# A rewritten stage between edges and nodes in a two-layer graph transformer

**Profile.** How to read it: one execution, slowest core, us unless ns; L and a number is a source line. 1 busy time by engine, 2 the same in 40 slices (tenths; PEclk the granted TensorE clock), 3 DMA queues, 4 the chain that set the end, 5 groups by cost and what they waited for, 6 DMA issues and landing times. The chain is left out here.

```text
span 7459.9 us, 76486 instructions
## 1 busy us (share of the span) xinstructions
PE 3951.7 (53%) x19279; PEld 2901.1 (39%) x19280; DVE 3710.7 (50%) x6764; ACT 1686.1 (23%) x4125; POOL 3822.9 (51%) x3959
## 2 busy tenths in 40 slices
PE   3888444544544445444388844544545544445514
PEld 1323344444444444444233334444444444444414
DVE  3544444444444544444566644444444544444447
ACT  1444111111111111111266611111111111111116
POOL 5564555555555555555133355555555555555554
PEclk8888666666666666666689966666666666666656
DMA  8989444444444444444389844444444444444421
GB/s 177 371 349 369 155 132 139 138 132 138 138 132 139 137 133 139 132 139 134 106 364 373 347 122 137 139 133 140 138 132 138 139 133 140 134 137 139 122 57 29
DMA packets 413476, 1234.48 MB, mean 165 GB/s; under 512 B 169651, under 2 KB 222903, under 8 KB 362130
## 3 DMA queue, kind: packets, MB, share of 16 engines
q0 software_dynamic: 202768, 852.28, 34.1%
q10 hardware_dynamic: 89044, 234.66, 8.8%
q1 hardware_dynamic: 121302, 144.14, 7.2%
HBM read 576.49 MB, written 726.60 MB: 175 GB/s over the span
## 5 line engine op out<-in xcount | busy, mean ns | idle before, releaser
L1154 POOL DMA_INDIRECT kv_e<-table_d,row_s x1568 | 1486.5, 948 | 1276.7 <-issue 861.5
L1154 POOL DMA_INDIRECT kv_e_<-table_d,row_s_ x1568 | 1486.5, 948 | 1273.8 <-issue 858.0
L1305 PE MATMUL qe_ps_<-q_w_,of_rank_ 128*128 (+1 forms) x3168 | 566.3, 328 | 555.5 <-issue 536.6
L1305 PE MATMUL qe_ps<-q_w,of_rank 128*128 (+1 forms) x3168 | 541.3, 322 | 424.7 <-issue 403.7
L1339 PE MATMUL sum_ps<-pv,to_rank 128*128 128x136 f32 x3136 | 627.0, 380 | 227.4 <-DVE pv L1252 226.1
L1339 PE MATMUL sum_ps_<-pv_,to_rank_ 128*128 128x136 f32 x3136 | 627.0, 380 | 226.9 <-DVE pv_ L1252 226.1
L1339 PEld LDWEIGHTS sum_ps<-pv,to_rank 128*128 128x128 f32 x3136 | 594.8, 280 | 268.7 <-issue 263.1
L1339 PEld LDWEIGHTS sum_ps_<-pv_,to_rank_ 128*128 128x128 f32 x3136 | 594.8, 281 | 268.1 <-issue 262.6
L1305 PEld LDWEIGHTS qe_ps_<-q_w_,of_rank_ 128*128 128x128 f32 x3168 | 481.4, 230 | 554.9 <-issue 551.3
L1305 PEld LDWEIGHTS qe_ps<-q_w,of_rank 128*128 128x128 f32 x3168 | 464.3, 225 | 426.7 <-issue 401.1
L1209 DVE TENSOR_TENSOR to_rank_<-fixed_ps_,local_c 128x512 f32<-128x512 f32 x396 | 254.0, 683 | 519.9 <-remote 458.5
(11 more groups left out here) (406 smaller groups left out, 6998.8 us busy)
## 6 DMA issues: line engine op xcount, KB each, us to landing
part_d<-sums ACTq DMA_DIRECT2D x105, 1088.0 KB
part_d<-sums_ ACTq DMA_DIRECT2D x98, 1088.0 KB
local_b<-local_d SPq DMA_DIRECT2D x100, 512.0 KB
local_b_<-local_d SPq DMA_DIRECT2D x100, 512.0 KB
kv_e<-table_d,row_s POOLq DMA_INDIRECT x1568
kv_e_<-table_d,row_s_ POOLq DMA_INDIRECT x1568
q_w<-q_d SPq DMA_DIRECT2D x100, 64.0 KB
q_w_<-q_d SPq DMA_DIRECT2D x100, 64.0 KB
```

The source lines that it names most:

```text
L1154: pool.indirect_dma_start(out=kv_e[:, b, t, :], out_offset=None, in_=table_d, in_offset=bass.IndirectOffsetOnAxis(ap=row_s[:, b, t:t + 1], ...
L1305: last = pe.matmul(qe_ps[:, t * D:(t + 1) * D], of_rank[:, b, t, :], rows, start=True, stop=True)
```

**Timings so far.**

| | us |
|---|---|
| median of 3 runs (least and most) | 7460.75 (7452.71, 7463.87) |
| profiled execution | 7461.75 |
| its span | 7459.9 |

**Reference program.**

```
def gt_layer(x, ntype, etype, src, dst, ...):
    k, q, v = (typed_linear(x, ntype, W).reshape(n, H, HS) for W in (Wk, Wq, Wv))
    kT = einsum('nhd,htdo->nhto', k, Watt);  vT = einsum('nhd,htdo->nhto', v, Wmsg)
    kw = kT[src, :, etype];  m = vT[src, :, etype]
    a = einsum('ehd,ehd->eh', kw, q[dst]) * pri[:, etype].T / SQRT_D
    att = edge_softmax(a, dst, n)
    hag = segment_sum((m * att[:, :, None]).reshape(-1, H * HS), dst, n)
    h = silu(typed_linear(hag, ntype, Wa))
    alpha = sigmoid(skip[ntype])[:, None]
    h = h * alpha + x * (1.0 - alpha)
    return layernorm(h) * g + b
h = x
for l in range(2): h = gt_layer(h, ...)
out = layernorm(x + h @ ff_w + ff_b)
```

**Change tried.** The middle stage keeps the maxima and the sums as 112 x 112 tiles (rows: 14 groups x 8 heads; columns: the 112 tiles of a group). DVE scans all groups side by side; the last column of each is taken by a small product (hot_h) to 8 x 14, scanned there, and brought back by another (pick_h). The values stay in [128 x tiles], but in four pieces of up to four groups; the weight that passes on is spread over lanes by 14 products with a selecting tile (sel), which POOL makes by a count and a compare.

- The edge stage ends with SP's loads of 13 groups of first parts (part_f) and the maxima (part_m); the last group's part_f is loaded by ACT in the middle. ACT's waits for its last stores go.
- Skip weights and constant tiles (weigh_skip, lay_out_tiles) are made by DVE ahead of the edge loop, after loads by SP there.
- h_sb is scaled by ACT, slot by slot (keep_rest).
- The clear block behind the middle goes: POOL clears in the middle, and the middle's own semaphores in the next table stage. Memsets of agg, hag_t and edge_w move to POOL in the middle, and with them SP's loads of layer 1's edge weights.
- x is stored to x_d by SP ahead of the first edge loop and loaded back in the middle of layer 1; 57 gathers of x (36 there, 21 in the final stage) and DVE's memset of w_buf go.
- prep tiles, sums, parts and two of three piece buffers share one SBUF tile (arena).

```diff
@@ edges, POOL / SP / ACT
-                early = (NG - 1) * GT // CT
                 for b in range(2):
-                    pool.wait_ge(s_out[b], ONE + 16 * len(range(b, early, 2)))
+                    pool.wait_ge(s_out[b], stored + 16 * len(range(b, early, 2)))
...
+                sp.dma_start(skip_b[:], skip[l:l + 1, :].broadcast_to([P, NT])).then_inc(s_skip, 16)
+                if not l:
+                    for array, tile in ((cont_d, into_off), (single_d, pass_off)):
+                        for g in range(NG):
+                            sp.dma_start(tile[g * H:(g + 1) * H, :], array[g * GT:(g + 1) * GT].rearrange("(a n) -> a n", a=1).broadcast_to([H, GT])
+                                         ).then_inc(s_edge, 16)
+                    sp.dma_start(x_d, h_sb[:].rearrange("p k d -> p (k d)")).then_inc(s_x, 16)
                 with sp.Fori(0, NCH // 2) as i:
...
+                sp.dma_start(part_f[:, 0:NG - 1, :], first_rows[:, 0:NG - 1, :]).then_inc(s_first, 16)
+                for b in range(2):
+                    sp.wait_ge(s_endsd[b], ONE + NCH // 2 * 16)
+                sp.dma_start(part_m, max_d.rearrange("(g t h) k -> t g (h k)", t=GT, h=H)).then_inc(s_maxima, 16)
...
+                act.wait_ge(s_skip, 16)
+                act.activation(skip_b[:], skip_b[:], ACT.Exp, scale=-1.0).then_inc(s_gate, 1)
                 if not l:
                     act.wait_ge(s_blank, 1)
...
-                for b in range(2):
-                    act.wait_ge(s_out[b], ONE + NCH // 2 * 16)
-                    act.wait_ge(s_endsd[b], ONE + NCH // 2 * 16)
@@ middle, POOL
+                pool.iota(sel[:].rearrange("t g (h d) -> t g h d", h=H), [[H, NG], [1, H], [0, HS]], base=0, channel_multiplier=-1,
+                          allow_small_or_imprecise_dtypes=True).then_inc(s_sel, 1)
+                pool.wait_ge(s_sel, 1)
+                pool.tensor_scalar(sel[:], sel[:], 0.0, None, ALU.is_equal).then_inc(s_sel, 1)
+                for b in range(2):
+                    pool.wait_ge(s_out[b], stored)
                 gather_last(pool, NG - 1)
-                if l == L - 1:
-                    pool.wait_ge(s_zero, 1)
-                    pool.wait_ge(s_copy, NG)
-                    for k in range(XEARLY):
-                        gather_x(pool, w_buf[:, k * D:(k + 1) * D], k, s_x)
-                    pool.wait_ge(s_x, 16 * XEARLY)
+                if l < L - 1:
+                    pool.memset(edge_w[:], 0.0).then_inc(s_blank, 1)
+                for name in old:
+                    pool.sem_clear(sems[name])
+                up.clear(pool)
@@ middle, ACT
+                keep_rest(range(12))
+                for b in range(2):
+                    act.wait_ge(s_out[b], stored)
+                act.dma_start(part_f[:, NG - 1, :], first_rows[:, NG - 1, :]).then_inc(s_first, 16)
+                for i in range(2):
+                    act.wait_ge(s_ready, i + 1)
+                    act.activation(weight[:, 2 * i:2 * i + 2, :], weight[:, 2 * i:2 * i + 2, :], ACT.Exp).then_inc(s_exp, 1)
...
+                act.copy(across[:].rearrange("t a n -> t (a n)"), max_ps[0:GT, 0:2 * GT]).then_inc(s_rest, 1)
+                keep_rest(range(12, NS))
@@ middle, DVE (second half)
+                dve.wait_ge(s_last, l * (16 * NG) + 16 * (NG - 1))
+                for j in range(3):
+                    weigh_last(j)
+                dve.wait_ge(s_last, (l + 1) * (16 * NG))
+                dve.wait_ge(s_first, 32)
+                dve.tensor_copy(ends_c[:, 0], part_l[:, :, D:REC])
+                dve.tensor_copy(ends_c[:, 1], part_f[:, :, D:REC]).then_inc(s_sums, 1)
+                weigh_last(3)
+                dve.wait_ge(s_rest, 1)
+                weigh_first(0)
+                weigh_first(1)
+                scan_out(0)
...
@@ final stage
-                        if k + XEARLY < NS:
-                            gather_x(pool, w_buf[:, (k + XEARLY) * D:(k + XEARLY + 1) * D], k + XEARLY, s_x)
...
-            up.clear(dve)
             dve.wait_ge(s_w, 32)
```

More of the change, by code:

```diff
@@ L71 @@
 ONE = 1
+ARENA_PIECES = 2
+MID = ("skip", "gate", "edge", "const", "maxima", "first", "sel", "turn", "carry", "carried", "v", "ready", "exp", "across",
+       "spread", "spreadc", "lo", "loT", "scan", "sums", "rest", "back", "used", "end", "rec", "store", "w", "blank")
 BIG = 1.0e30
@@ L1126, in program @@
             s_win, s_fixed = sem("e_win"), sem("e_fixed")
+            s_skip, s_gate, s_edge, s_const, s_maxima, s_first = (sem("c_" + n) for n in (
+                "skip", "gate", "edge", "const", "maxima", "first"))
+            s_x = sem("x_kept")
+            stored = ONE + l * (NCH // 2 * 16)
+            early = (NG - 1) * GT // CT
             if not l:
@@ L1365, in program @@
-        with nc.Block() as block:
-            s_load, s_wide, s_turn, s_copy, s_v, s_exp, s_back, s_rec, s_out, s_w, s_skip, s_gate, s_x, s_zero = (
-                sem("c_" + n) for n in ("load", "wide", "turn", "copy", "dve", "exp", "back", "rec", "out", "w", "skip", "gate", "x", "zero"))
+        sel = sb(st, "sel", [GT, NG, P])
+        own_max = sb(st, "own_max", [GT, GT])
+        run_max = sb(st, "run_max", [GT, GT + 1])
+        top = sb(st, "top", [GT, GT])
+        weight = sb(st, "weight", [GT, 4, GT])
@@ new lines, in program @@
+        by_head = lambda a: a.rearrange("t g (h d) -> t g h d", h=H)
+        LM, PASS, INTO, FM = range(4)
+        old = [name for name in sems if name not in prep_sems | keep]
+        with nc.Block() as block:
+            (s_edge, s_maxima, s_first, s_sel, s_turn, s_carry, s_carried, s_v, s_ready, s_exp, s_across, s_spread, s_spreadc, s_lo, s_loT,
+             s_scan, s_sums, s_rest, s_back, s_used, s_end, s_rec, s_store, s_w, s_blank) = (sem("c_" + n) for n in (
+                 "edge", "maxima", "first", "sel", "turn", "carry", "carried", "v", "ready", "exp", "across", "spread", "spreadc", "lo", "loT",
+                 "scan", "sums", "rest", "back", "used", "end", "rec", "store", "w", "blank"))
+            s_out = [sem(f"e_out{b}") for b in range(2)]
+            s_x = sem("x_kept")
+            stored = ONE + (l + 1) * (NCH // 2 * 16)
+            first_rows = part_d[0:ET, :].rearrange("(g t) f -> t g f", t=GT)
+            own = lambda w: weight[:, w, :]
@@ L1420, in _, with keep_rest @@
-                for g in range(NG):
-                    act.wait_ge(s_turn, g + 1)
-                    for i, row in enumerate(turned):
-                        last = act.copy(row[:, g * GT:(g + 1) * GT], tile_ps[:, g % 2, i // 4, i % 4 * GT:(i % 4 + 1) * GT])
-                    last.then_inc(s_copy, 1)
-                for n, tile in ((5, lm), (7, through), (10, into), (11, fm)):
-                    act.wait_ge(s_v, n)
-                    act.activation(tile[:], tile[:], ACT.Exp).then_inc(s_exp, 1)
+                def keep_rest(ks):
+                    for k in ks:
+                        act.activation(h_sb[:, k, :], h_sb[:, k, :], ACT.Identity, scale=rest[:, k:k + 1], bias=nil[:, 0:1])
```

448 lines of the change are left out of this document (291 added, 157 removed).

**Estimate beforehand.** Bound taken: serial middle stages of 94.9 and 116.5 us, DVE busy two thirds. Terms -60 - 82 - 4 - 7 - 6 + 8 = -151, with the stall -177: 7461.75 to 7284.75, as median 7284 us; range 7258 to 7328.

**Effect.** The edit saved 2.2% of the run time.

The changed kernel takes 7288.46 us (median of 8 executions, 7285.31 to 7296.8), the kernel before, timed beside it, 7456.73 (8 executions, 7448.74 to 7468.24): a ratio of 0.9775, 95% interval 0.9764 to 0.9786. It is faster by 168 us. The forecast was 7284, range 7258 to 7328. The profiled executions are 7461.75 and 7284.29, their spans 7459.9 and 7282.3: 177.6 apart.

The account below looks back on a forecast made before the run.

Parts of the forecast that it names:

- The middles: Both middle stages: 34.5 us each against 94.9 in layer 0 and 116.5 in layer 1, so -60 and -82 us.
- the gather's landing: Middle stages: POOL's last gather issues 8 us after the start and lands 3.3 us later, at 11.5.
- POOL's compare: Middle stages, ahead of the last gather: between 1.8 and 8 us; at 8, both stages 4 us longer.
- SP's edge weights ahead of the store: Middle of layer 0: layer 1's edge weights queue before the store, costing 0 to 5.6 us; taken as 0.
- The Trainium skill's rule: Middles: POOL's compare could hold DVE once for its own length, 4 us a layer worse; taken as nothing.
- Next stage: Layer 0, stage after the middle: memsets have gone ahead, first gather stood 4.2 us behind the start; -4 us.
- final stage's start: Up to the first normalise: the same wait goes and a group's third gather comes 2.6 us earlier; -7 us.
- First groups: Final stage: 2 us less for each of three groups as gathers of x go; -6 us (0 to -12).
- The stall: Final stage, 34.2 us between two normalises while PE's register loads are slow; taken as gone, -26 us.
- Rival 1: Final stage: the stall stays or comes back elsewhere on the path; -151 us, 7310 in all; chance 0.25.
- The edge stage's start: Layer 0: skip load, 28 small loads and a 3.74 MB store of h_sb precede the flags; +8 us (0 to +20).
- rival 3: Edge loops: new code place lengthens each of 196 chunks; 1.4 us a chunk is +274, 7558 in all; chance 0.03.

Follow-up runs that it names:

- experiment 5: The changed kernel with the compare that makes sel moved from POOL to DVE, POOL keeping the count; 7268.31 us.
- experiment 1: The kernel before with all 57 gathers of x in the middle of layer 1 (36 before), none in the final stage; 7454.43 us.
- experiment 2: The changed kernel with 64 more small PE products (128 in the trace) at the end of the middle of layer 1; 7282.8 us.
- experiment 3: The changed kernel with the store of h_sb to DRAM behind SP's edge loop instead of ahead of it; 7277.93 us.
- experiment 4: The changed kernel with the 28 small loads ahead of the edge loop replaced by two with the same content; 7276.93 us.
- experiment 7: The changed kernel with POOL's 93 clears and its memsets in a block of their own behind the middle; 7299.95 us.

**Why the prediction was right or wrong.**

*The middles* (-60, -82) held within 2 us (-60.3, -80.7), but parts of their working were off and offset each other. Forecast too long: the memsets that follow the gather (10 us; 4.6 in layer 0). Forecast too short: the gather's landing, 3.3 us from issue to use, measured 5.6 in layer 0 and 7.5 in layer 1 (7035.35 to 7042.88). Loads of weights in the one and the load of x in the other are under way then; that they are the reason is not shown. The chain behind the landing was forecast at 17 us and took 15.6. POOL's compare, taken as 4 us between 1.8 and 8, took 4.75, the count 2.24. ACT's last scaling starts at 3599.1, 31 us after the start and 3 before the end: inside its cover, as said, with little left. SP's edge weights ahead of the store, taken as 0, held by less: their issue ends at 3596.17 and the store issues at 3596.83. In experiment 5 they are the limit.

*The Trainium skill's rule.* The prediction weighed "SBUF — State Buffer", section "Who interferes with whom", against rows in which only POOL had grown, and took nothing for it. It should have had a price: a DVE operation with two SBUF inputs met POOL's reading compare and took 1.89 us (2.07 in layer 1) instead of 0.34. A hold for the compare's whole length is not what the record shows: the operation ends at 3574.25, the compare by its recorded span at 3575.43, and between the two another operation with two SBUF inputs (L1667, 3574.78) took its usual 0.28. The 4 us a layer were too much for a further reason: the last gather's landing decided the middle, so taking the hold away brought about 1.

*Next stage* (-4) and *final stage's start* (-7) held: -4.15 and, with the middle of layer 1, -87.7 against -89. *First groups* (-6, of 0 to -12) gave -4.0.

*The stall* is the step that failed. "I take it as gone: -26" gave -16.35. The prediction saw that "Its end falls where the x gathers end", and took the x gathers for what went. But the length goes with the whole unbroken stream, and of its 42 gathers 21, those of the parts, were left: the ring of four buffers, which was in the code, lets POOL issue them without a stop. That number was the term to size. The sentence "POOL gathered as densely from 7210.20 on, while PE still ran fast, so gathers alone don't explain it" fits what the runs show, as the spell begins at the same place of the stage's code; the mistake is to take from it that the stall would go as a whole. Rival 1 (it stays, at its full 26) was not right either. One of the prediction's own signs of being wrong, the slow spell showing up again, came true. The Trainium skill's "Runtime: NRT & Kernel Launch", section "Instruction fetch mechanics", from which the prediction drew a place in PE's code, doesn't account for the stall's length: experiment 1 halves it with that code unchanged, and in experiment 2 the code is shifted and the gap stays at 17.89. Whether the fetching of code has a part in where the spell begins, no run here shows.

*The end of the final stage* (-8.6) was not in the sum. Experiment 1, which has no x gathers there either, needs 185.6 us from the fourth normalise, the kernel before 191.3: 5.7 of the 8.6 go with the x gathers that had stood between the others. The other 2.9 are not explained; experiments 2, 3, 4, 5 and 7, with the changed kernel's code there, scatter as much (181.6 to 184.6).

*The edge stage's start* (+8, of 0 to +20) came at +4.65. The store's wire was one cause; the other, 28 loads, was priced at 0.35 us each from a single store's row and cost 1.02 on the mean, and DVE's cover, "its 9.99 us wait", did not hold for work that itself waits for those loads.

*The loop* (rival 3): 98 chunks of layer 1 took 2.2 us less than before in all. It didn't come.

**What to carry to other kernels.**

When an engine has a slow spell, ask apart where it begins and what it ends with: line up both ends with the start and the end of every long stream on the other engines, and with the place in the engine's own code, in more than one kernel. If a change takes away a part of such a stream, size the part that is left. A stream of gathers on POOL that runs far ahead of its consumer can cost another engine more than running ahead gives; here a ring of two buffers was 7 us better than one of four. Small loads in a row are to be counted by the issuing queue's own rows for such loads, not by one store's issue.

**What the runs showed of the hardware that was not expected.**

- In an unbroken stream of gathers 1.3 us apart on POOL, many of PE's sequencer instructions take 0.68 to 0.72 us (register loads took 0.30 before, others 0.02 to 0.16), from 15 to 22 us after the stream's start to within 3 us of its end; with 12 gathers in 15.5 us two were slow.
- A DVE product of 14 columns takes 1.35 us beside POOL's count over 1792 columns, 0.23 alone; a copy of 112x112 takes 0.98 beside POOL's memset of 2304 columns, 0.22 without.
- The same compare of 112x1792 takes 4.75 us on POOL and 1.09 on DVE.
- Broadcast loads in a row on SP's queue issue at 0.66 us each in one half of 28 and at 1.38 in the other; two loads with the same contents issue in 1.9 us (780.11 to 782.05).
